# Mixture-of-experts results added into the output rows by accumulating indirect DMA

## What was changed

Attention plus residual is stored to the output in eight chunks as they become ready, five ahead of the load of the table and three behind it. Each expert tile's two halves are then added to rows of the output in DRAM by an indirect DMA with an add. A free slot adds into a spare row behind the 4096 real ones. An expert's tile waits, by a count read into a register, until all scatters of the earlier experts have landed, since two experts can add to one row; tiles of one expert do not wait for each other. VectorE forms the counts and the row numbers. The results buffer, its loads and the final adds are gone. The load of `Wo` moves to GpSimd's queue.

```diff
-NO_ROW = TOPK * T
+NO_ROW = 1 << 20
...
+            def base(g):
+
+                sp.wait_ge(base_ready, (g + 1) * OC // NJ)
+                sp.dma_start(x_view(out)[:, g * OC // NJ:(g + 1) * OC // NJ],
+                             X[:, OC * g:OC * (g + 1), :].rearrange("p (b j) d -> p b j d", j=NJ)).then_inc(s_base, 16)
+            for g in range(OUT_CHUNKS - 3):
+                base(g)
             sp.wait_ge(s_scat, 16 * TOPK * NT)
             slots = rows_dram.rearrange("(t p) w -> p t w", p=P)
             sp.dma_start(SLOT_ROWS[:, 0:MOE_TILES * SUB, :], slots[:, 0:MOE_TILES * SUB]).then_inc(s_load, 16)
 
-            sp.wait_ge(s_ysc, 16 * MOE_TILES * SUB)
-            yv = y_dram.rearrange("(k p t) d -> p k t d", k=TOPK, p=P)
-            for g in range(OUT_CHUNKS):
-                for k in range(TOPK):
-                    sp.dma_start(YB[:, k, OC * g:OC * (g + 1), :], yv[:, k, OC * g:OC * (g + 1)]).then_inc(s_yb[g], 16)
-            for g in range(OUT_CHUNKS):
-                sp.wait_ge(s_fin, g + 1)
-                sp.dma_start(x_view(out)[:, g * OC // NJ:(g + 1) * OC // NJ],
-                             X[:, OC * g:OC * (g + 1), :].rearrange("p (b j) d -> p b j d", j=NJ)).then_inc(s_out, 16)
-            sp.wait_ge(s_out, 16 * OUT_CHUNKS)
+            for g in range(OUT_CHUNKS - 3, OUT_CHUNKS):
+                base(g)
+            sp.wait_ge(s_yadd, 16 + 16 * MOE_TILES * SUB)
...
+            nc.gpsimd.dma_start(Wo_sb[:], wo).then_inc(s_yadd, 16)
...
+            nc.gpsimd.iota(spare_row[:], pattern=[[P, MOE_TILES * SUB]], base=T, channel_multiplier=1)
...
-            ids = SLOT_ROWS[:].bitcast(i32)
-            pool.wait_ge(s_load, 16)
-            for t in range(MOE_TILES * SUB):
-                if t % SUB == 0:
-                    pool.wait_ge(m_y, t // SUB + 1)
-                nc.gpsimd.indirect_dma_start(
-                    y_dram, bass.IndirectOffsetOnAxis(ap=ids[:, t, D:D + 1], axis=0), YT[:, t, :], None,
-                    bounds_check=NO_ROW - 1, oob_is_err=False).then_inc(s_ysc, 16)
+            pool.wait_ge(s_rowid, 1)
+            pool.wait_ge(s_added, 1)
+            for t in range(MOE_TILES):
+                if t % GROUP == 0:
+                    added = list(nc.values_load_multi_w_load_instructions(
+                        added_i[0:1, t:t + GROUP], engines=[mybir.EngineType.Pool], min_val=16,
+                        max_val=16 + 16 * SUB * MOE_TILES)[1])
+                pool.wait_ge(m_y, t + 1)
+                if t == 0:
+                    pool.wait_ge(s_base, 16 * OUT_CHUNKS)
+                else:
+                    pool.wait_ge(s_yadd, added[t % GROUP])
+                for i in range(SUB):
+                    nc.gpsimd.indirect_dma_start(
+                        out, bass.IndirectOffsetOnAxis(ap=row_id[:, t * SUB + i:t * SUB + i + 1], axis=0),
+                        YT[:, t * SUB + i, :], None, compute_op=ALU.add).then_inc(s_yadd, 16)
...
+                link(V.tensor_tensor(before[:], ended[:], spread(ntile.unsqueeze(1), 1, ROOM), ALU.mult))
+                link(V.tensor_reduce(added_f[:], before[:], AX.X, ALU.add))
+                V.tensor_scalar(added_i[:], added_f[:], 16.0 * SUB, 16.0, ALU.mult, ALU.add).then_inc(s_added, 1)
...
+            dve.wait_ge(s_load, 16)
+            V.tensor_tensor(row_id[:], SLOT_ROWS[:].bitcast(i32)[:, 0:MOE_TILES * SUB, D], spare_row[:],
+                            ALU.min).then_inc(s_rowid, 1)
...
-            for g in range(OUT_CHUNKS):
-                dve.wait_ge(s_yb[g], 32)
-                at = slice(OC * g, OC * (g + 1))
-                V.tensor_tensor(X[:, at, :], X[:, at, :], YB[:, 0, at, :], ALU.add).then_inc(s_comb, 1)
-                dve.wait_ge(s_comb, g + 1)
-                V.tensor_tensor(X[:, at, :], X[:, at, :], YB[:, 1, at, :], ALU.add).then_inc(s_fin, 1)
...
-    out = nc.dram_tensor("out_0", (NBATCH, NJ * P, D), f32, kind="ExternalOutput").ap()
+    out = nc.dram_tensor("out_0", (T + MOE_TILES * TS, D), f32, kind="ExternalOutput").ap()
```

More of the change, by code:

```diff
@@ L54, with program @@
 NEG = -3.0e38
-def program(nc, x, wq, bq, wk, bk, wv, bv, wo, bo, rm, wr, br, w1, b1, w2, b2, out, rows_dram, y_dram):
+def program(nc, x, wq, bq, wk, bk, wv, bv, wo, bo, rm, wr, br, w1, b1, w2, b2, out, rows_dram):
     f32, f32r, f16, bf16 = mybir.dt.float32, mybir.dt.float32r, mybir.dt.float16, mybir.dt.bfloat16
@@ L73, in program @@
         XS = SLOT_ROWS[:, 0:TOPK * NT, :].rearrange("p (k t) w -> p k t w", k=TOPK)
-        YB = SLOT_ROWS[:, :, :].rearrange("p t w -> p (t w)")[:, 0:TOPK * NT * D].rearrange(
-            "p (k t d) -> p k t d", k=TOPK, d=D)
         WRAW = sb("WRAW", [P, ROOM * SUB * D])
@@ L82, in program @@
         PREFILL = sb("PREFILL", [P, PRE, ROWW])
+        spare_row, row_id = sb("spare_row", [P, MOE_TILES * SUB], i32), sb("row_id", [P, MOE_TILES * SUB], i32)
+        before = sb("before", [P, ROOM, E])
+        added_f, added_i = sb("added_f", [P, ROOM]), sb("added_i", [P, ROOM], i32)
         XN = sb("XN", [P, 2, RT, D])
@@ L195, in program @@
         s_mread = sem("maxima_read")
[L196 to L199, removed]
+        s_yadd = sem("y_added")
+        s_norm, s_hi16 = sem("norm_step"), sem("hidden_hi")
+        s_base, s_added, s_rowid = sem("base_written"), sem("added_before_ready"), sem("row_ids_made")
         block = ctx.enter_context(nc.Block())
@@ L243, in x_view @@
         def x_view(dram):
-            return dram.rearrange("b (p j) d -> p b j d", j=NJ)
+            return dram[0:T].rearrange("(b p j) d -> p b j d", p=P, j=NJ)
         @block.sync
@@ L250, in _ @@
                 sp.dma_start(X[:, FC * g:FC * (g + 1), :].rearrange("p (b j) d -> p b j d", j=NJ),
-                             x_view(x)[:, g * FC // NJ:(g + 1) * FC // NJ]).then_inc(s_x[g], 16)
+                             x_view(x.rearrange("b s d -> (b s) d"))[:, g * FC // NJ:(g + 1) * FC // NJ]).then_inc(s_x[g], 16)
             sp.wait_ge(s_pre, 1)
@@ L314, in _ @@
                                 allow_small_or_imprecise_dtypes=True))
-            nc.gpsimd.iota(XS.bitcast(i32)[:, :, :, D], pattern=[[T, TOPK], [1, NT]], base=0,
-                           channel_multiplier=NT).then_inc(s_const, 1)
+            nc.gpsimd.iota(spare_row[:], pattern=[[P, MOE_TILES * SUB]], base=T, channel_multiplier=1)
+            for k in range(TOPK):
+                last = nc.gpsimd.iota(XS.bitcast(i32)[:, k, :, D], pattern=[[NJ * P, NBATCH], [1, NJ]], base=0,
+                                      channel_multiplier=NJ)
+            last.then_inc(s_const, 1)
             G = nc.gpsimd
@@ L365, in _ @@
             act.dma_start(B_REP[:, FEAT + D:NBIAS], bo.partition_broadcast(P)).then_inc(s_early, 16)
-            act.dma_start(Wo_sb[:], wo).then_inc(s_late, 16)
             act.dma_start(b1_sb[:], b1.rearrange("e (p c) -> p e c", c=HCH)).then_inc(s_late, 16)
@@ L1018, in _ @@
             pe.wait_ge(s_bias, 1)
-            pe.wait_ge(s_late, 16 * 3)
+            pe.wait_ge(s_late, 16 * 2)
+            pe.wait_ge(s_yadd, 16)
             step(0, 0)
@@ L1126 @@
     f32 = _mybir.dt.float32
-    out = nc.dram_tensor("out_0", (NBATCH, NJ * P, D), f32, kind="ExternalOutput").ap()
+    out = nc.dram_tensor("out_0", (T + MOE_TILES * TS, D), f32, kind="ExternalOutput").ap()
     rows_dram = nc.dram_tensor("slot_rows", (SLOTS, ROWW), f32, kind="Internal").ap()
-    y_dram = nc.dram_tensor("expert_results", (TOPK * T, D), f32, kind="Internal").ap()
-    program(nc, *args, out, rows_dram, y_dram)
+    program(nc, *args, out, rows_dram)
     r = _run(nc, [arrays], core_ids=[0])
-    return r.results[0]["out_0"]
+    return r.results[0]["out_0"][0:T].reshape(NBATCH, NJ * P, D)
```

## The program it belongs to

```python
xn = _layernorm(x, axis=-1)
# attention: 16 heads of 8, features elu(.)+1, then @ Wo + bo
# experts
logits = xf @ Wr + br
topk_logits, topk_idx = jax.lax.top_k(logits, 2)
gates = jax.nn.softmax(topk_logits, axis=1)
dense_gates = jnp.zeros((T, E)).at[jnp.arange(T)[:, None], topk_idx].set(gates)
h = jax.nn.relu(jnp.einsum('td,edh->teh', xf, W1) + b1)
y = jnp.einsum('teh,eho->teo', h, W2) + b2
ffn = jnp.einsum('te,teo->to', dense_gates, y)
return x + attention(xn) + ffn
```

## Baseline

| what | value |
|---|---|
| median of the runs | 351.49 us |
| span of the profiled execution | 349.9 us |
| TensorE, VectorE, GpSimd busy | 289.8, 267.4, 168.0 us |
| last TensorE work ends | about 322.4 us |
| last scatter of results starts | 326.85 us |
| DMA packets and bytes | 28892, 32.90 MB |

### Its profile

One profiled execution on the slowest core, in us unless ns is written; L12 is line 12 of the kernel. 1 busy time (PEld: TensorE's weight loads), 2 busy tenths in 40 slices (PEclk: granted clock), 3 DMA queues, 4 the chain that ended last, 5 costly groups with the idle time before them and its releaser, 6 DMA issues.

```text
span 349.9 us, 8725 instructions
## 1 busy us (share of the span) xinstructions
PE 289.8 (83%) x2782; PEld 268.5 (77%) x2798; DVE 267.4 (76%) x567; ACT 191.0 (55%) x425; POOL 168.0 (48%) x179
## 2 busy tenths in 40 slices
PE   0479999999999999999959898999899799897000
PEld 0159888999999999999958797898799699896000
DVE  1889798899888788887771699499499499898075
ACT  0376576776666577777950665466366366562000
POOL 7133000017777777771000077477487577777300
PEclk9995589999999999999996999899899899999655
DMA  6999600001111111116960001001001001010298
GB/s 194 312 378 312 245 0 2 1 2 54 55 53 53 57 53 48 53 53 160 296 156 2 1 34 46 32 34 47 30 33 45 38 30 42 29 39 23 74 340 307
DMA packets 28892, 32.90 MB, mean 94 GB/s; under 512 B 5169, under 2 KB 20022, under 8 KB 28864
## 3 DMA queue, kind: packets, MB, share of 16 engines
q1 hardware_dynamic: 21552, 23.10, 20.8%
q0 software_dynamic: 4544, 8.47, 6.9%
q10 hardware_dynamic: 2768, 0.96, 1.2%
HBM read 16.64 MB, written 16.79 MB: 96 GB/s over the span
## 4 chain that ended last, share of the span: by engine, by line
PE 43%; POOL 19%; issue 12%; DMA 10%; DVE 9%; ACT 2%; ACTq 2%; POOLq 0%; DVEq 0%; SPq 0%
POOL slot_rows L342 18%; DMA SLOT_ROWS<-slot_rows 6%; PE bank L1054 5%; PE bank L1056 4%; PE bank L1070 4%; PE bank L1069 4%; PE bank L1055 4%; PE bank L1071 4%; PE bank L904 4%; PE bank L1041 3%; PE bank L889 2%; PE bank L942 2%; DMA SLOT_ROWS<-expert_results 2%; PE bank L880 2%; ACTq L362 1%
## 5 line engine op out<-in xcount | busy, mean ns | idle before, releaser
L350 POOL DMA_INDIRECT expert_results<-WRAW,SLOT_ROWS x78 | 90.7, 1163 | 77.8 <-DVE WRAW L830 65.3
L342 POOL DMA_INDIRECT slot_rows<-SLOT_ROWS,slot_i x64 | 63.1, 985 | 60.6 <-DVE slot_i L774 41.4
L491 ACT ACTIVATE KF<-bank,b1s 128x256 f32<-128x256 f32 x156 | 61.1, 474 | 41.9 <-PE bank L1056 40.4
L1069 PE MATMUL bank<-W2h,QF 128*128 x312 | 57.9, 226 | 1.6 <-DVE QF L797 1.6
L1070 PE MATMUL bank<-W2l,QF 128*128 x312 | 57.6, 225 | 0.0
L1071 PE MATMUL bank<-W2h,QF 128*128 x312 | 57.5, 225 | 0.0
L942 PEld LDWEIGHTS bank<-VA,KF 128*128 128x128 f32 x256 | 48.3, 198 | 5.7 <-issue 1.0
L797 DVE TENSOR_TENSOR QF<-KF,QF 128x1024 f16<-128x1024 f32 x39 | 47.8, 1225 | 1.4
L1054 PE MATMUL bank<-XTS,W1l 128*128 128x256 f16 x156 | 43.9, 281 | 0.4 <-issue 0.2
L1056 PE MATMUL bank<-XTS,W1h 128*128 128x256 f16 x156 | 44.2, 283 | 0.0
L1055 PE MATMUL bank<-XTS,W1h 128*128 128x256 f16 x156 | 43.9, 282 | 0.0
(11 more groups left out here) (194 smaller groups left out, 685.5 us busy)
## 6 DMA issues: line engine op xcount, KB each, us to landing
slot_rows<-PREFILL SPq DMA_DIRECT2D x20, 260.0 KB, 3.2
SLOT_ROWS<-slot_rows SPq DMA_DIRECT2D x1, 5070.0 KB, 20.9
WRAW<-in_L_ffn_W SPq DMA_DIRECT2D x2, 2048.0 KB, 12.8
SLOT_ROWS<-expert_results SPq DMA_DIRECT2D x16, 256.0 KB, 6.0
X<-in_L_attn_x SPq DMA_DIRECT2D x4, 512.0 KB, 8.2
out<-X SPq DMA_DIRECT2D x8, 256.0 KB, 5.4
expert_results<-WRAW,SLOT_ROWS POOLq DMA_INDIRECT x78
slot_rows<-SLOT_ROWS,slot_i POOLq DMA_INDIRECT x64, 2.3
```

Of the source, the lines that this page charges most:

```text
L342: nc.gpsimd.indirect_dma_start(rows_dram, bass.IndirectOffsetOnAxis(ap=slot_i[:, c:c + 1], axis=0), XS[:, c // NT, c % NT, :], None).then_ ...
L350: nc.gpsimd.indirect_dma_start(y_dram, bass.IndirectOffsetOnAxis(ap=ids[:, t, D:D + 1], axis=0), YT[:, t, :], None, bounds_check=NO_ROW - ...
L491: last = nc.scalar.activation(Hf[:, u, c * TS:(c + 1) * TS], up_bank(u, c), ACT.Relu, bias=b1s[:, ds(e, 1), c:c + 1].rearrange("p a c -> p ...
L1069: mm(to, hl, hi, start=(c == 0), stop=False)
```

## Expected

The prediction took GpSimd to follow the tiles, with the tail after the last scatter setting the end: 351.5 us less the 20.9 us tail plus 5 us for stalls and the slower last landing, about 336 us, range 331 to 348 us.

## Timing with the edit

New time over old: 1.1334, so slower.

The changed kernel is slower: 398.77 us in the median of four runs (395.6 to 401.46) against 351.44 us before. The ratio is 1.1334, with a 95% interval of 1.1273 to 1.1395. The four runs lie in two pairs, near 396 and near 401 us, and the profile is of the run of 395.6 us. One run of the kernel without the subtraction further down (691.74 us) and one of the kernel before beside it (523.22 us) fell in a slow state of the chip, and the medians given there are of the fast runs alone.

What follows compares the result with a forecast made beforehand.

Steps and rivals of the forecast that it cites:

- GpSimd follows the tiles: Expert stage: a half tile's scatter takes 0.98 us, the next starts 1.29 us after it, so a tile costs 2.58 us.
- A tail of 20.9 us leaves the path: After the last scatter lands at 329.0 us: loads back, 16 adds and stores up to 349.9 us, 20.9 us, go.
- Eight stalls of some 2 us: GpSimd waits at seven expert changes and before empty tiles; most fit idle time, two add 4 us, last landing 1 us.
- The way to the other side: On GpSimd, 78 accumulating scatters of 1.7 us plus 0.3 us gap, eight 2 us stalls: 376 us; slower, chance 0.16.

## Review

### Why the prediction was wrong

**The main cause.** An indirect scatter that adds takes GpSimd longer than one that overwrites: 1.55 us in place of 0.96 to 0.98 us in the median, and 1.90 in place of 1.16 us in the mean of the two kernels. There are 78 of them, each at least 0.30 us behind the one before, and GpSimd had only about 12 us to spare over the whole expert stage (35.2 us idle among its scatters before, of which 77 gaps of 0.30 us are 23.1 us). With the 78 scatters made plain again and everything else of the change kept, the kernel took 340.78 us; with the add it takes 398.77 us. The 58 us between them turn a change that gains 11 us (340.78 against 351.84 us) into one that loses 47 us.

**GpSimd follows the tiles, at 0.98 us a scatter and 1.29 us from one start to the next.** This is the step that failed. The prediction carried the time of a plain scatter over to an accumulating one. The new scatter takes GpSimd 1.86 us from start to start even with VectorE idle, so a tile of two costs 3.7 us. TensorE starts a tile every 2.9 us, with longer steps at each turn of eight, and needs 27.5 us from one turn to the next, or 3.4 us a tile, as the chain of waits of the kernel before shows (start us, us, what; L1041 are the transposes with which a tile begins, and the first and last line begin a turn):

```profile
246.37 0.60 PE bank L1041 x4
...
251.60 0.22 PE bank L1041 x4
...
254.48 0.22 PE bank L1041 x4
...
273.86 0.62 PE bank L1041 x4
```

So GpSimd fell behind even at 1.55 us, and with the mean of 1.90 us, 4.4 us a tile, far behind. The tiles themselves did not come later: VectorE had formed the last result at 320.3 us, against 323.5 us before, and GpSimd then still had 31 of the 78 scatters to send, against 3 before. The bytes do not set the extra time: with half of each row left out a scatter stayed at 1.555 us. It is not a wait for earlier transfers either, since a scatter sent with all earlier ones landed took the same 1.55 us. What in the add costs GpSimd the 0.57 us, no run shows.

**What the prediction did not have at all** is the stretch to some 2.5 us beside a busy VectorE. Most of it comes from the subtraction that forms the low half of the hidden values, 1.23 us a tile with two operands in SBUF. With that subtraction left out the scatters' busy time fell from 147.9 to 125.0 us and the kernel took 375.38 us. With the f16 cast moved to ScalarE instead, scatters of 2.57 us stayed and the kernel took 394.29 us. The trace of the kernel before showed the stretch already: its scatter of 1.95 us at 253.62 us, twice the usual 0.98 us, started 0.14 us into a subtraction (VectorE's timeline: start us, us, line).

```profile
253.48 1.22 DVE L797 TENSOR_TENSOR QF<-KF,QF 128x1024 f16<-128x1024 f32 x1
```

The Trainium skill, in "SBUF — State Buffer", section "Who interferes with whom", says that a VectorE instruction with two SBUF inputs contends with a GpSimd instruction that reads SBUF, and that the order of issue decides which of them blocks. The trace agrees on the subtraction that starts first: with the cast on ScalarE a scatter that started 0.09 us after it took 2.56 us, and one that started together with it took 1.55 us. It shows no block the other way: in the changed kernel a subtraction that started 0.36 us into a scatter, at 198.78 us, took 1.23 us as ever. That it is the reading of the row numbers in SBUF that is held up, no run shows. The same place reports that this kind of operation did not stall a DMA in its probe; here the subtraction held up the issue of indirect ones by about 1 us, and the measurement decides.

**A tail of 20.9 us leaves the path.** Right in kind, a little too large. The prediction counted from the landing of the last scatter to the end of the span and took all of it away. From the start of the last scatter to the end it was 23.1 us before and is 6.6 us after, 16.4 us less. The landing is about 3.3 us of the 6.6 us, so some 3.4 us of the 20.9 us stayed; the profile does not show what fills them.

**Eight stalls of some 2 us, mostly hidden, with a slower last landing 5 us in all.** The size of one was right: an add lands 3.27 us after its start, within the 3 to 4 us that were estimated, and a change of expert shows 2.4 to 2.5 us of idle time in seven of the eight cases, of which 0.3 us is the usual gap. That most would be hidden was wrong, because GpSimd no longer had idle time to hide them in. Without any waits the kernel took 389.79 us, so they cost about 9 us. With plain scatters, which land sooner, the way from the first scatter to the last was 131.0 us with the waits in it, against 125.0 us before: 6 us, near the 5 us of the prediction. Of the eight waits one fell in the last seven tiles, where the prediction had two.

**The way to the other side** was named: an accumulating scatter of 1.7 us, eight stalls, 376 us. The mechanism was the right one, and the chance of 0.16 for slower was small for a price that no row had shown. The size was too small as well: the mean is 1.90 and not 1.7 us. The 1.7 us came from no row. With scatters of plain length the forecast of 336 us, with its range up to 348 us, would have met the 340.78 us measured.

### What to carry to other kernels

An operation that no row of the profile shows has no price yet: a plain scatter's time is no price for an accumulating one, and if the engine that issues it has little time to spare, that one number decides the change. Before a read-modify-write in DRAM takes the place of a load, an add and a store, count its issues times the time of one on the issuing engine against the tail that is removed: 78 times 0.57 us was twice the 20.9 us tail. When an instruction has two typical durations in one trace, lay the timelines of two engines beside each other and look at which starts first, and do so before a forecast too: the plain scatters of the kernel before showed 0.98 and 1.95 us already.

### What the runs showed of the hardware

- An accumulating indirect scatter of 128 rows takes 1.55 us of GpSimd, a plain one 0.96 us, in the same kernel; it makes 112 more DMA packets (13312 against 4576 for 78 scatters and the rest of the queue) and one followed in each chain of waits lands 3.27 us after its start against 2.25 us.
- Its time is the same for two lengths of row: 1.555 us for rows of 512 and of 256 bytes.
- A VectorE subtraction with two SBUF operands (1.23 us) that starts just ahead of such a scatter lengthens it to 2.56 us; started together, the scatter takes 1.55 us and the subtraction 1.27 us. A scatter that started 0.08 or 0.71 us into the subtraction ended 1.42 us after it, and one that started 0.06 us into the f16 cast (0.69 us) ended 1.42 us after the cast.
